# A decoder layer on one core: a new order of the groups of work in a software-pipelined step, and a new border of the step

## The diff under test

The step's border is moved: on TensorE the step now begins with logits, which stood in the middle, so the groups that stood between the new border and the old one get a lag higher by one (for TensorE logits, x_columns, r_columns, values, x_queries, p_columns, mix, sum_states, read). Beyond that turn of the wheel the order is changed: on TensorE x_queries and r_columns move ahead of p_columns and values, r_logits moves between p_columns and mix, x_scores and f_columns between mix and read, sum_states behind counts, o_columns behind x_project_o. On VectorE causal_scores moves ahead of x_statistics, r_norm ahead of x_norm, the f_statistics and f_norm pair ahead of causal_mix, and end_states to the end of the step, ahead of the next step's queries_keys. LAGS becomes five. No group's own instructions are changed.

```diff
--- before.py
+++ after.py
@@ -61,7 +61,7 @@
 FT = F // P
 CLAMP = 10000.0
 X2_LAG = 3
-LAGS = 4
+LAGS = 5
 PARTS = 3
 ONES_AT = KL
 PLACES_AT = KL + PARTS
@@ -222,14 +222,14 @@
         bank = [banks[:, i * 512:(i + 1) * 512] for i in range(8)]
 
         turns = [
-            [("counts", 4), ("e_cols0", 2), ("read", 0)],
-            [("qk", 0), ("scores0", 0), ("mix0", 0)],
-            [("f_cols", 0), ("decay_cols", 0), ("scores1", 0), ("mix1", 0)],
-            [("vf", 0), ("ks_cols", 0), ("logits", 0), ("r_cols", 3)],
-            [("o_cols", 1), ("values", 2), ("sums", 0)],
-            [("x_scores0", 2), ("p_cols", 0)],
-            [("x_scores1", 2), ("gates", 0), ("y", 1), ("e_cols1", 2), ("xq", 1)],
-            [("r_logits", 4), ("xy", 3), ("x_cols", 1)],
+            [("read", 1), ("counts", 4), ("e_cols0", 2)],
+            [("mix0", 1), ("qk", 0), ("scores0", 0)],
+            [("mix1", 1), ("f_cols", 0), ("decay_cols", 0), ("scores1", 0)],
+            [("logits", 1), ("r_cols", 4), ("vf", 0), ("ks_cols", 0)],
+            [("values", 3), ("sums", 1), ("o_cols", 1)],
+            [("p_cols", 1), ("x_scores0", 2)],
+            [("xq", 2), ("x_scores1", 2), ("gates", 0), ("y", 1), ("e_cols1", 2)],
+            [("x_cols", 2), ("r_logits", 4), ("xy", 3)],
         ]
         tile = {t: bank[i][:, :] for i, turn in enumerate(turns) for t, _ in turn}
         KEYS_AT = ("x_cols", "read")
@@ -651,15 +651,15 @@
                     f_power(n, c, b)
 
             def step(run):
+                run(2, x_power)
                 run(0, f_power_later)
+                run(5, send_rows)
                 run(2, values)
                 run(1, head_power)
                 run(0, both_gates)
-                run(4, send_rows)
                 run(1, keys)
+                run(1, hidden_keys)
                 run(3, r_power)
-                run(1, hidden_keys)
-                run(1, x_power)
 
             over_chunks(step)
 
@@ -830,24 +830,24 @@
                 act.activation(r_e[:, :], gap[:, :], ACT.Exp).then_inc(re_ok, 1)
 
             def step(run):
+                run(5, router_exp)
+                run(3, e_columns)
+                run(2, x_columns)
+                run(1, context_keys)
+                run(1, softmax_exp)
+                run(4, r_columns)
+                run(2, x_queries)
+                run(1, p_columns)
                 run(0, f_columns)
+                run(3, x_denominators)
+                run(1, squares)
                 run(0, f_absolute)
-                run(4, router_exp)
                 run(0, qk_sigmoid)
                 run(0, one_minus)
                 run(0, gates)
                 run(1, o_columns)
                 run(2, x_exp)
                 run(0, ks_columns)
-                run(0, context_keys)
-                run(2, e_columns)
-                run(1, x_columns)
-                run(0, softmax_exp)
-                run(2, x_denominators)
-                run(3, r_columns)
-                run(0, p_columns)
-                run(1, x_queries)
-                run(0, squares)
 
             def split_weights(e, par, piece):
                 m, i = piece // 2, piece % 2
@@ -1236,31 +1236,31 @@
                     small_tables()
 
             def step(run):
+                run(1, queries_keys)
+                run(1, slot_values)
+                run(4, residual2)
+                run(1, states_and_values)
+                run(4, r_statistics)
+                run(2, residual1)
+                run(1, scores_and_context)
+                run(2, x_statistics)
+                run(4, r_norm)
+                run(2, x_norm)
+                run(1, slot_logits)
+                run(1, gate_probs)
                 run(0, f_statistics)
+                run(1, sum_and_values)
                 run(0, f_norm_and_context)
-                run(1, end_states)
+                run(1, mix_and_tables)
+                run(4, top_two)
+                run(2, x_maximum)
                 run(1, head_squares)
-                run(2, x_maximum)
+                run(3, x_outputs)
                 run(1, head_outputs)
                 run(2, x_less)
-                run(4, top_two)
                 run(0, log_gates)
                 run(4, places)
-                run(0, queries_keys)
-                run(0, slot_values)
-                run(3, residual2)
-                run(0, states_and_values)
-                run(3, r_statistics)
-                run(1, residual1)
-                run(1, x_statistics)
-                run(0, scores_and_context)
-                run(1, x_norm)
-                run(3, r_norm)
-                run(0, slot_logits)
-                run(0, gate_probs)
-                run(0, sum_and_values)
-                run(2, x_outputs)
-                run(0, mix_and_tables)
+                run(1, end_states)
 
             def split_weights(e, par, piece):
                 m, i = piece // 2, piece % 2
@@ -1611,29 +1611,29 @@
                     query_positions()
 
             def step(run):
+                run(1, logits_and_values)
+                run(2, x_columns)
+                run(4, r_columns)
+                run(3, values)
+                run(2, x_queries)
+                run(1, p_columns)
+                run(4, r_logits)
+                run(1, mix)
                 run(2, x_scores)
                 run(0, f_columns)
-                run(4, r_logits)
+                run(1, read_and_positions)
                 run(0, project_vf)
                 run(0, project_qk_and_context)
-                run(1, o_columns)
                 run(4, counts)
+                run(1, sum_states)
                 run(0, sum_gates)
                 run(3, x_project_o)
+                run(1, o_columns)
                 run(0, decay_columns)
                 run(0, ks_columns)
                 run(1, project_o)
                 run(0, scores_and_values)
                 run(2, e_columns)
-                run(0, logits_and_values)
-                run(1, x_columns)
-                run(2, values)
-                run(3, r_columns)
-                run(0, p_columns)
-                run(1, x_queries)
-                run(0, mix)
-                run(0, sum_states)
-                run(0, read_and_positions)
 
             over_chunks(step)
```

## The computation

```python
x = x + gated_slot_attention(layernorm(x))   # 4 heads, 64 slots: a recurrence along the 512 tokens
x = x + cross_attention(layernorm(x), ctx)   # 16 heads, 64 keys per sequence, position biases, 1 + sum(exp)
x = x + moe(layernorm(x))                    # router: 2 of 8 experts, capacity 1280; silu(x W1) * (x W3) W2
```

## The kernel as it stood

| what | value |
|---|---|
| time, median of three | 1482.98 us |
| profiled execution: its time, its span | 1488.88 us, 1487.1 us |
| TensorE, VectorE, ScalarE, GpSimd busy over the span | 91%, 62%, 43%, 28% |
| 400 to 700 us (300 us of the first part): TensorE, VectorE, ScalarE, GpSimd busy | 270.29, 228.94, 147.19, 113.30 us |
| 760 to 780 us (the end of the drain): TensorE busy | 3.25 of 20 us |
| 880 to 1000 us (experts): TensorE busy | 120.00 of 120 us |

### Its profile

How to read it: one execution, slowest core, us unless ns; L and a number is a source line. 1 busy time by engine, 2 the same in 40 slices (tenths; PEclk the granted TensorE clock), 3 DMA queues, 4 the chain that set the end, 5 groups by cost and what they waited for, 6 DMA issues and landing times. The chain is left out here.

```text
span 1487.1 us, 33174 instructions
## 1 busy us (share of the span) xinstructions
PE 1351.6 (91%) x11241; PEld 1183.3 (80%) x11241; DVE 914.7 (62%) x2771; ACT 637.4 (43%) x1628; POOL 412.8 (28%) x741
## 2 busy tenths in 40 slices
PE   7789998998999898899639999999999999999995
PEld 5566666666666666666529999999999999999995
DVE  4467777777777777777635555455554545555442
ACT  2255545445554544554324444344443434444331
POOL 3114334433433443343230111221211112121122
PEclk9699999999999999999859999999999999999998
DMA  3731030000101110010013241422314142231111
GB/s 89 205 109 32 16 117 32 31 18 32 32 17 32 32 31 18 32 32 13 22 42 111 33 114 30 114 37 65 86 30 116 30 114 38 67 84 30 29 23 22
DMA packets 67321, 80.17 MB, mean 54 GB/s; under 512 B 11090, under 2 KB 60723, under 8 KB 67154
## 3 DMA queue, kind: packets, MB, share of 16 engines
q1 hardware_dynamic: 52562, 59.09, 13.0%
q0 software_dynamic: 14592, 18.91, 7.6%
HBM read 44.04 MB, written 33.96 MB: 52 GB/s over the span
## 5 line engine op out<-in xcount | busy, mean ns | idle before, releaser
L886 ACT ACTIVATE h_a<-banks 128x256 f32<-128x256 f32 x320 | 122.6, 383 | 370.3 <-PE banks L1356 369.5
L1290 DVE TENSOR_TENSOR h_f<-banks,h_a 128x256 f32<-128x256 f32 x320 | 135.6, 424 | 162.3 <-ACT h_a L886 157.9
L502 POOL TENSOR_TENSOR idle_g<-half 128x1 f32<-128x1 f32 x176 | 39.0, 222 | 595.3 <-DVE y_s L1309 412.1
L1356 PE MATMUL banks<-xe_t_hi,w_even_hi 128*128 128x256 f32 x640 | 180.9, 283 | 0.0
L1356 PE MATMUL banks<-xe_t_hi,w_odd_hi 128*128 128x256 f32 x640 | 180.4, 282 | 0.0
L1356 PE MATMUL banks<-xe_t_lo,w_even_hi 128*128 128x256 f32 x640 | 179.1, 280 | 0.0
L1356 PE MATMUL banks<-xe_t_hi,w_even_lo 128*128 128x256 f32 x640 | 179.0, 280 | 0.0
L1356 PE MATMUL banks<-xe_t_lo,w_odd_hi 128*128 128x256 f32 x640 | 178.8, 279 | 0.0
L1356 PE MATMUL banks<-xe_t_hi,w_odd_lo 128*128 128x256 f32 x640 | 178.8, 279 | 0.0
L875 ACT ACTIVATE h_t_hi<-h_f 128x256 fp32r<-128x256 f32 x320 | 131.8, 412 | 27.5 <-DVE h_f L1290 26.8
L1297 DVE TENSOR_TENSOR h_t_lo<-h_f,h_t_hi 128x256 fp32r<-128x256 f32 x320 | 133.6, 418 | 6.1 <-ACT h_t_hi L875 4.7
(11 more groups left out here) (239 smaller groups left out, 3432.8 us busy)
## 6 DMA issues: line engine op xcount, KB each, us to landing
raw<-in_w SPq DMA_DIRECT2D x24, 1024.0 KB, 8.4
expert_rows<-empty SPq DMA_DIRECT2D x4, 2580.0 KB, 11.7
xe<-expert_rows SPq DMA_DIRECT2D x40, 258.0 KB, 2.8
xin<-in_x SPq DMA_DIRECT2D x32, 128.0 KB, 2.4
out_dram<-x SPq DMA_DIRECT2D x32, 128.0 KB, 1.7
out_dram<-y_s,token POOLq DMA_INDIRECT x80, 3.8
mask_i<-in_mask SPq DMA_DIRECT2D x32, 32.0 KB, 1.8
expert_rows<-r_xn,send POOLq DMA_INDIRECT x64, 2.9
```

Of the source, the lines that this page charges most:

```text
L502: return pool.tensor_tensor(idle_g[:, i:i + 1], half[:, 0:1], half[:, 0:1], ALU.add)
L886: act.activation(h_a[:, f % 2, :], bank[2 + f % 4][:, 0:GS], ACT.Silu).then_inc(silu_ok, 1)
L1290: dve.tensor_tensor(h_f[:, f % 2, :], bank[2 + f % 4][:, GS:2 * GS], h_a[:, f % 2, :], ALU.mult)\
L1356: last = pe.matmul(dst, lhs, rhs, start=(i == 0), stop=(i == len(pairs) - 1))
```

## Expected

TensorE was taken to bound the chunk steps, busy in 270.29 of 300 us. Terms of -1.5 + 0.6 gave about 0.9 us per step, some 28 us in 30 steps: 1455 us, with 1434 to 1476 us 8 times in 10.

## On the chip

New time over old: 0.9729, so faster.

The kernel after takes 1445.01 us (median of four runs, 1442.3 to 1445.22) against 1484.41 us before (median of four, 1481.63 to 1488.12): ratio 0.9729, 95% interval 0.9703 to 0.9755, so 39.4 us or 2.7% less. The profiled execution of the kernel before took 1488.88 us, more than any of these four, and that of the kernel after 1442.3 us, the least of its four; so the difference of their spans (1487.1 and 1440.6 us), 46.5 us, is larger than that of the medians.

The account below looks back on a forecast made before the run.

Parts of the forecast that it names:

- the size of a step: Chunk part: of TensorE's about 2.1 us of waits per step, about 0.9 us go, some 28 us in 30 steps.
- The experts and the drain: Experts stay as they are, TensorE busy throughout; the drain has one more step by count but was priced at nothing.
- VectorE's slack: Chunk step: VectorE has 4 to 5 us of slack per step, while TensorE bounds the step.
- x_queries ahead of p_columns covers the wait for b_p: TensorE, slot softmax: x_queries, 1.13 us, between logits and p_columns covers the wait for b_p, 0.64 us per step.
- the new wait: TensorE at mix, with only r_logits between it and p_columns: 0.3 us of waiting for the copy of p is new.
- a_s made earlier: VectorE makes a_s ahead of the cross-attention statistics, which takes away most of TensorE's 0.40 us wait per step.
- the forecast charged 0.3: x_statistics after a_s and r_norm ahead of x_norm make x_columns on TensorE wait 0.3 us more than before.
- The charge for r_norm ahead of x_norm: VectorE: part of the 0.3 us more that x_columns waits, as x_norm already idles 0.62 us for its power on GpSimd.
- sum_states and o_columns cover the wait for decay: TensorE: sum_states and o_columns put ahead of decay_columns cover the wait for decay, 0.31 us per step.
- The way to a slower time: end_states ahead of queries_keys on VectorE delays s, states, a_s, x_xn: 0.8 us more per step, about 1508 us; slower 0.07.

## Looking back

### Why the prediction was right on the direction and on the size of a step, and where its terms missed

The forecast was 1455 us, 28 us less, with 1434 to 1476 us as the range; measured is 1445.01 us, 39.4 us less.

**The main cause.** The reordered middle of the step makes the kernel faster: independent work was put between the links of the slot softmax chain, in which TensorE (logits), ScalarE and VectorE (b_p), TensorE (p_columns), ScalarE (the copy p_t), TensorE (mix), VectorE (bt_s) and TensorE (read) follow each other. So TensorE no longer waits at p_columns for b_p and at read for bt_s, and little at mix for p_t. With that middle and the new border, and all the rest of the change undone, the kernel took 1449.74 us, 32.7 of the 39.4 us; its steady step was 20.81 us, against 21.69 before and 20.71 with the whole change. The new border in itself brings nothing that can be measured: with the step turned and its order kept, 1480.68 us against 1482.48. How much of the middle is TensorE's order and how much VectorE's was not shown apart.

**Right, in part by luck: the size of a step.** The forecast took TensorE's 2.1 us of idle rows per step as all there is to win, and 0.9 us of it as won. 27 steps took 0.98 us less each, 26.5 us. But only 0.49 us of that came out of idle rows, and the terms below miss on both sides, so that the sum came out is partly luck. The experts and the drain were said not to change, which held: the drain took 78.98 us before and 80.06 us after. VectorE's slack, said to be 4 to 5 us a step, is 5.1 us by the busy times of the page before (228.94 of 300 us); nothing hung on it.

**Half right: x_queries ahead of p_columns covers the wait for b_p, 0.64 us a step.** The wait went. But that swap alone, in the kernel before, brought 12.9 us and not 20: with nothing left between p_columns and mix, TensorE waited 0.57 us for p_t instead. What it won is about 0.4 us a step, the time by which mix follows p_columns sooner (0.97 us for 1.38). The forecast's 0.3 us for the new wait, with r_logits in between, was near: 0.25 us.

**Without a price: x_scores and f_columns between mix and read.** From that swap alone to the whole middle the step falls by another 0.49 us (21.30 to 20.81). The forecast gave the cover of read no term, as no row of idle time stood there. The traces show three covers, though no run takes them apart: r_logits behind p_columns takes some 0.33 us off the wait for p_t, read is 0.20 us shorter, as bt_s, for which it had waited in every step, is ready more than 1 us ahead, and the wait of 0.18 us for f_xnt, the copy behind f_columns, is gone. Waits in the gate chain grew against them.

**Wrong: a_s made earlier takes 0.40 us a step away.** The wait went, and x_xn, which now follows a_s on VectorE, waits 0.57 us a step more than before, where the forecast charged 0.3. With that order of VectorE put back in the kernel after, it took 1448.75 us, 3.7 us more with overlapping intervals and 20.74 us a step against 20.71, with TensorE waiting for a_s again in place of x_xn. logits follows a_s and x_columns follows both logits and x_xn; the exchange moves a wait from one to the other. The charge for r_norm ahead of x_norm was none: r_norm runs while VectorE would wait for x_rstd, and 0.51 us of that idle time is left.

**Wrong in its reason: sum_states and o_columns cover the wait for decay, 0.31 us.** The wait for decay is gone in the kernel after, but it is gone as well with the middle alone, where those two stand as before; there it has moved up the gate chain (VectorE's g_s, TensorE's sum of the gates, ScalarE's decay, TensorE's transposes of it), and TensorE waits 0.47 us a step for g_s. With sum_states and o_columns moved too, g_s waits 0.08 us, zv 0.12 and s_s 0.08, nearly as much in sum as decay before. All the orders outside the middle, these two among them, are worth 0.10 us a step (20.81 to 20.71).

**Left out: busy time that was waiting.** The forecast counted idle rows alone. Over 20 steps TensorE's idle time fell by 9.9 us, and its busy time by 9.8 us for the same 3302 matmuls at a granted clock of 1.00. Groups next to a wait are longer in the profile: the two rows of read showed no idle time at all, yet they waited for bt_s, and are 4.0 us shorter now. This 0.49 us a step made good what the forecast had overrated.

**Left out: the start.** Of the 39.4 us the 27 steady steps give 26.5; as the drain hardly changed, the remaining 13 us are left for the first chunks, on which the forecast put nothing. There VectorE made small tables of about 4.4 us ahead of f_norm of the second chunk, and TensorE waited 5.12 us; after, 0.98 us. With only those tables moved, the kernel before took 1478.5 us, 5.0 us less. How the other 8 us split between the covers in the first steps and TensorE's clock is open. In single profiles the first four steps took 107.0 us before, 103.2 with the border alone, 94.7 with the swap alone, 89.2 with the middle alone and 85.5 after, but the clock differs between these profiles. In the profile before, the granted clock was 0.50, that is 1.2 GHz, from 60 to 70 us, behind 20 us in which TensorE was busy for 14.81; in the profile after it was 1.00 there, behind 20 us with 15.46 busy, and with the border alone 0.51, behind 20 us with 15.71 busy. It differs from run to run of one kernel (before: 1476.8 us at a mean clock of 0.974, 1489.6 us at 0.967), and no run here holds it fixed.

**The way to a slower time, taken only a little.** end_states ahead of queries_keys on VectorE was to push s and the states back and cost 0.8 us a step. In the kernel after TensorE waits 0.08 us a step for s_s and 0.12 us for zv, of end_states; before, neither stood in its chain of waits.

### What to carry to other kernels

The row of a wait says how long the engine stands, not what removing it brings: follow the chain to the next link, and cover each link of it, or the wait moves on by one. On in-order engines the order of the one that feeds and the order of the one that reads out have to be chosen together: a few groups put back on TensorE, against VectorE's order, cost more than the whole change had won (1545.5 us against 1445.01). Turning the border of a pipelined step, with each engine's order round the wheel kept, changed nothing here; look at the first chunks by themselves, where one-time work can stand ahead of the chain.

### What the runs showed that was not expected

Half of the steady gain lay in TensorE's busy rows (392.36 to 382.57 us for the same matmuls at a granted clock of 1.00), so idle rows alone understate what waits cost. And an order that fits badly is dear: with the softmax groups put back on TensorE and ScalarE but not on VectorE, VectorE stood 3.63 us for the logits of the router, and the kernel took 1545.5 us, 4.1% more than the one before the change.
